# A new order of step 0 and of the weight pieces, and the first chunk's feed-forward tiles one at a time

### What is the reference?

```python
# x: (1, 4096, 256), 16 heads of 16; hidden 1024
h = layernorm(x)
q = h @ q_w.T + q_b
xd = conv(h, conv_w, stride 2, width 3, per channel) + conv_b    # 2048 keys
k, v = xd @ k_w.T + k_b, xd @ v_w.T + v_b
x = x + softmax(q k^T / 4) v @ out_w.T + out_b

def bitlinear(x, w):
    scale = clip(mean(abs(w), axis=1), 1e-5)
    return x @ (clip(round(w / scale), -1, 1) * scale).T
h = layernorm(x)
r = relu(bitlinear(h, w_fc) + gate * (h @ v.T @ fast_b.T @ u.T))
x = x + bitlinear(r * r, w_proj)
```

### What was edited?

The weight pieces get new steps. The value bias goes from step 3 to 45, "low" from 5 to 39, the first two sizes from 7 and 9 to 4 and 5, and the last piece from 55 to 51. The SP queue's loads of the first three rows of w_fc hang on ("size", 0) instead of on the value bias. The last other keys (3, 0) and (3, 1) are made in two halves, each followed by one search unit, and step 0 itself has no search unit in its own order any more. The first chunk's feed-forward tiles, two at a time in four steps before, are made over steps 57 to 62, and its projection moves from step 54 to 53. The copy of the first chunk's turned attention goes from VectorE to ScalarE.

```diff
-        WORK = ((3, "value_bias", 0), (5, "low", 0), (7, "size", 0), (9, "size", 1), (11, "w1", 0), (12, "size", 2),
-                (13, "w1", 1), (15, "size", 3), (17, "w1", 2), (19, "size", 4), (20, "w1", 3), (21, "size", 5),
-                (23, "w1", 4), (24, "size", 6), (27, "w1", 5), (28, "size", 7), (29, "w1", 6), (31, "w1", 7),
-                (32, "u", 0), (33, "half_size", 0), (35, "half_size", 1), (39, "w2", 0), (41, "w2", 1),
-                (43, "half_size", 2), (44, "ut", 0), (45, "half_size", 3), (47, "ut", 1), (49, "scale", 0),
-                (51, "w2", 2), (55, "w2", 3))
+        WORK = ((4, "size", 0), (5, "size", 1), (7, "w1", 0), (9, "size", 2), (11, "w1", 1), (12, "size", 3),
+                (15, "w1", 2), (17, "size", 4), (18, "zeros", 0), (19, "w1", 3), (20, "size", 5), (21, "size", 6),
+                (23, "w1", 4), (25, "size", 7), (27, "w1", 5), (28, "w1", 6), (29, "w1", 7), (30, "u", 0),
+                (31, "half_size", 0), (33, "half_size", 1), (35, "ut", 0), (36, "ut", 1), (37, "w2", 0),
+                (39, "low", 0), (41, "w2", 1), (43, "half_size", 2), (44, "half_size", 3), (45, "value_bias", 0),
+                (47, "scale", 0), (49, "w2", 2), (51, "w2", 3))
...
-        TAIL_STEPS = (53, 54, 57, 58, 59, 60, 61)
-        TAIL_STAGES = ("turn_attn", "project", "turn_x2", *range(FP))
+        TAIL = {52: ("turn_attn",), 53: ("project",), 56: ("turn_x2",), 57: (0,), 58: (1, 2), 59: (3,), 60: (4, 5),
+                61: (6,), 62: (7,)}
...
-            def other_keys(s, t):
+            def other_keys(s, t, half=None):
...
-                for k in range(KC):
+                for k in range(KC) if half is None else (half,):
...
-            other_keys(3, 0)
+            for k in range(KC):
+                other_keys(3, 0, k)
+                done = max_scores(done, done + 2)
             for step, (b, j) in enumerate(STEP):
                 at, end = (2 * goal[step] if step else done), 2 * goal[step + 1]
                 for gp in range(GP):
-                    if at < end:
+                    if at < end and step:
                         score_and_search(step, gp, at)
                         at += 2
                     else:
                         score_pair(step, gp)
                     if step == 0 and gp == 0:
-                        other_keys(3, 1)
-                        at = max_scores(at, at + 2)
+                        for k in range(KC):
+                            other_keys(3, 1, k)
+                            at = max_scores(at, at + 2)
                         values_of(7)
...
-                if stage == "turn_attn":
-                    i, bank = filled(("ta", FIRST))
-                    e.tensor_scalar(attnT[FIRST][:, :, :], bank.rearrange("p (k n) -> p k n", k=KC), 1.0, None,
-                                    ALU.mult).then_inc(s_emptied[i], 1)
-                elif stage == "project":
+                if stage == "project":
...
-            reduce_max(16, 19)
+            reduce_max(16, 20)
             lower_keys(3, 0)
-            reduce_max(19, 20)
+            reduce_max(20, 21)
             lower_keys(3, 1)
+            reduce_max(21, 22)
...
-                if step in tail_at and tail_at[step] == 0:
-                    pick_y(FIRST)
+                for stage in TAIL.get(step, ()):
+                    if stage == "turn_attn":
+                        turn_attn(FIRST)
+                    elif stage == 0:
+                        pick_y(FIRST)
...
-                if what == "value_bias":
+                if (what, n) == ("size", 0):
                     for f in range(AHEAD):
                         load_fc(f)
```

More of the change, by code:

```diff
@@ L345, in weight_uses @@
                     "w2": [("w2t", n // 2, n % 2)], "scale": [("scale",)]}.get(what, [])
-        TAIL_STEPS = (53, 54, 57, 58, 59, 60, 61)
-        TAIL_STAGES = ("turn_attn", "project", "turn_x2", *range(FP))
+        TAIL = {52: ("turn_attn",), 53: ("project",), 56: ("turn_x2",), 57: (0,), 58: (1, 2), 59: (3,), 60: (4, 5),
+                61: (6,), 62: (7,)}
         weights_at = {step: (what, n) for step, what, n in WORK}
-        tail_at = dict(zip(TAIL_STEPS, TAIL_STAGES))
         def tail_uses(c, stage):
-            return [("y", c)] * (stage == 0) + [tail_use(c, stage)]
+            return [("y", c)] * (stage == 0) + [tail_use(c, stage)] * (stage not in range(1, FT, 2))
         def tail_use(c, stage):
-            return {"turn_attn": ("ta", c), "project": ("o", c), "turn_x2": ("tx", c), "narrow": ("n", c)}.get(
-                stage, ("h", c, stage))
+            named = {"turn_attn": ("ta", c), "project": ("o", c), "turn_x2": ("tx", c)}
+            return named[stage] if stage in named else ("h", c, stage // 2)
         def units_of(b, slices):
@@ L392, in build_layer @@
                     table.lend(key)
-            if step in tail_at:
-                for key in tail_uses(FIRST, tail_at[step]):
+            for stage in TAIL.get(step, ()):
+                for key in tail_uses(FIRST, stage):
                     table.lend(key)
@@ L398, in build_layer @@
         for f in range(FP):
-            for key in tail_uses(LAST, f):
+            for key in tail_uses(LAST, 2 * f):
                 table.lend(key)
@@ L510, in direct_keys @@
                 ins.then_inc(s_projected, 1)
-            def other_keys(s, t):
+            def other_keys(s, t, half=None):
                 first, end, _, _ = TILES[t]
-                i, bank = lend(("rk", s, t))
+                i, bank = lend(("rk", s, t)) if half in (None, 0) else (USE["rk", s, t][0], banks[USE["rk", s, t][0]])
                 if s == 0 and t == 0:
                     e.wait_ge(s_const_k, 16)
-                for k in range(KC):
+                for k in range(KC) if half is None else (half,):
                     convolved(s, k)
@@ L520, in other_keys @@
                                    stop=(k == KC - 1))
-                ins.then_inc(s_filled[i], 1)
+                    if k == KC - 1:
+                        ins.then_inc(s_filled[i], 1)
             def values_of(pair):
@@ L743, in times_low, with widen @@
                 ins.then_inc(s_filled[i], 1)
-            def widen(c, fp):
-                if fp == 0:
+            def widen(c, tiles):
+                fp = tiles[0] // 2
+                if tiles[0] == 0:
                     times_low(c)
-                i, bank = lend(("h", c, fp))
-                if c == FIRST and fp == 0:
+                i, bank = lend(("h", c, fp)) if tiles[0] % 2 == 0 else (USE["h", c, fp][0], banks[USE["h", c, fp][0]])
+                if c == FIRST and tiles[0] == 0:
                     emptied(("w1", FT - 1))
                     emptied(("ut", 1))
-                for f in (2 * fp, 2 * fp + 1):
+                for f in tiles:
                     at = slice(f * P, (f + 1) * P)
@@ L761, in widen @@
                     ins = e.matmul(o, u_turned[:, at], y3[c][:, :], start=False, stop=True)
-                ins.then_inc(s_filled[i], 1)
+                if tiles[-1] % 2:
+                    ins.then_inc(s_filled[i], 1)
             def narrow(q, units, bank):
@@ L786, in tail @@
                 else:
-                    widen(FIRST, stage)
+                    widen(FIRST, (stage,))
             e.wait_ge(s_ident, 16)
@@ L863, in tensor @@
                     weights(*weights_at[step])
-                if step in tail_at:
-                    tail(tail_at[step])
+                for stage in TAIL.get(step, ()):
+                    tail(stage)
             for g in range(G):
@@ L883, in tensor @@
             for fp in range(FP):
-                widen(LAST, fp)
+                widen(LAST, (2 * fp, 2 * fp + 1))
             late_banks = [lend(("n", LAST, q)) for q in range(QT)]
@@ L1095, in tail @@
                         .then_inc(s_emptied[i], 1)
-                else:
+                elif stage != "turn_attn":
                     if stage == 0:
                         split_y(FIRST)
-                    hide(stage)
+                    if stage % 2:
+                        hide(stage // 2)
             def scale_first():
@@ L1184, in vector @@
             split_max(0)
-            reduce_max(16, 19)
+            reduce_max(16, 20)
             lower_keys(3, 0)
-            reduce_max(19, 20)
+            reduce_max(20, 21)
             lower_keys(3, 1)
+            reduce_max(21, 22)
             for step, (b, j) in enumerate(STEP):
-                reduce_max(goal[step], goal[step + 1])
+                if step:
+                    reduce_max(goal[step], goal[step + 1])
                 if j == BLOCK_STEPS[b] - LEAD and b + 1 < NB:
@@ L1585, in weights @@
                 if what == "low":
-                    j, k = USE["low",]
-                    e.wait_ge(s_filled[j], k + 1)
+                    split_low()
+                elif what == "zeros":
+                    for s in range(2):
+                        e.wait_ge(s_kout[s], STORES * 16)
```

(9 more changed lines are left out.)

### Where does the old version spend its time?

How to read it: one execution, slowest core, us unless ns; L and a number is a source line. 1 busy time by engine, 2 the same in 40 slices (tenths; PEclk the granted TensorE clock), 3 DMA queues, 4 the chain that set the end, 5 groups by cost and what they waited for, 6 DMA issues and landing times.

```text
span 312.0 us, 7431 instructions; the slowest of 8 cores (306.1 to 312.0 us)
## 1 busy us (share of the span) xinstructions
PE 284.3 (91%) x2349; PEld 164.9 (53%) x2349; DVE 232.3 (74%) x355; ACT 206.3 (66%) x407; POOL 116.9 (37%) x152
## 2 busy tenths in 40 slices
PE   3876999999977999998999999988999999898984
PEld 3732655535454554554555554544555554556974
DVE  1789987887786557898899998887889852581455
ACT  1168796333455447998989989877988868564061
POOL 8234550300000024888585581785268600200000
PEclk9999999999998558999999999999999999999999
DMA  5980356416697700000000002001000000000001
GB/s 129 328 284 34 83 161 169 97 34 145 176 196 139 151 1 3 9 28 4 19 18 21 2 3 67 4 3 41 28 4 0 2 3 2 2 2 2 1 34 36
DMA packets 13413, 19.24 MB, mean 62 GB/s; under 512 B 1920, under 2 KB 6848, under 8 KB 13376
## 3 DMA queue, kind: packets, MB, share of 16 engines
q1 hardware_dynamic: 13088, 18.69, 23.0%
q10 hardware_dynamic: 288, 0.08, 0.2%
HBM read 14.05 MB, written 4.46 MB: 59 GB/s over the span
## 4 chain that ended last, share of the span: by engine, by line
PE 58%; DVE 10%; issue 7%; DMA 6%; ACT 6%; POOL 5%; SPq 5%; DVEq 0%; POOLq 0%; ACTq 0%
PE bank L646 17%; PE bank L627 11%; PE wide L567 7%; PE bank L508 4%; DVE maxes L985 3%; ACT ring L1320 3%; DMA k_parts<-k_split 3%; DVE stats L903 2%; SPq L1685 2%; DMA gate_all<-gate 2%; DMA own<-x_own 2%; PE bank L532 2%; PE bank L519 2%; PE wide L609 1%; PE bank L609 1%
## 5 line engine op out<-in xcount | busy, mean ns | idle before, releaser
L985 DVE TENSOR_REDUCE maxes<-wide 128x2 f32<-128x1024 f32 x128 | 155.2, 1225 | 28.5 <-PE wide L567 27.2
L1320 ACT ACTIVATE ring<-bank 128x512 f32<-128x512 f32 x231 | 125.4, 598 | 32.4 <-PE bank L627 21.0
L567 PE MATMUL wide<-keys,queries 50*128 50x512 f32 x256 | 92.3, 468 | 0.0
L627 PE MATMUL bank<-queries,keys 50*128 50x256 f32 x432 | 84.1, 315 | 4.5 <-DVE maxes L985 2.7
L646 PE MATMUL bank<-ring,values 128*17 128x256 f32 x1008 | 82.2, 399 | 1.9 <-ACT oT L1326 0.7
L627 PEld LDWEIGHTS bank<-queries,keys 50*128 50x128 f32 x432 | 57.0, 195 | 46.9 <-issue 46.6
L567 PEld LDWEIGHTS wide<-keys,queries 50*128 50x128 f32 x256 | 45.0, 191 | 8.7 <-issue 8.7
L1493 POOL TENSOR_TENSOR rstd<-meanvar,half 128x4 f32<-128x4 f32 (+1 forms) x11 | 10.8, 978 | 54.2 <-DVE meanvar L911 54.2
L646 PEld LDWEIGHTS bank<-ring,values 128*17 128x17 f32 x1008 | 17.2, 96 | 20.4 <-issue 7.5
L1590 POOL MEMSET u_turned<- 128x1024 f32 x1 | 1.0, 956 | 51.7 <-PE bank L670 51.7
L1506 POOL TENSOR_TENSOR rden<-oT,inverse 128x8 f32<-128x8 f32 x7 | 11.6, 1661 | 22.1 <-ACT oT L1351 21.5
(11 more groups left out here) (192 smaller groups left out, 366.9 us busy)
## 6 DMA issues: line engine op xcount, KB each, us to landing
x_early<-x SPq DMA_DIRECT2D x4, 512.0 KB, 11.2
x_late<-x SPq DMA_DIRECT2D x4, 512.0 KB, 13.2
k_parts<-k_split SPq DMA_DIRECT2D x8, 256.0 KB, 3.9
keys<-k_parts SPq DMA_DIRECT2D x16, 128.0 KB, 4.1
keys<-k_parts SPq DMA_DIRECT2D x8, 256.0 KB, 5.3
k_parts<-k_split SPq DMA_DIRECT2D x8, 128.0 KB, 5.1
prep<-w_fc SPq DMA_DIRECT2D x8, 128.0 KB, 2.0
prep<-w_proj SPq DMA_DIRECT2D x2, 512.0 KB, 3.5
```

The source lines that it names most:

```text
L567: ins = e.matmul(wide[n % 2][:, half_rows * BANK:(half_rows + 1) * BANK], queries[rows, q // QT, hp, q % QT * P:(q % QT + 1) * P], keys[ro ...
L627: ins = e.matmul(bank[:, i * nq * P:(i + 1) * nq * P], keys[rows, hp, kt * P:(kt + 1) * P], queries[rows, q0 // QT, hp, :])
L985: e.tensor_reduce(maxes[:, BLOCKS[b][0], q, 2 * gp:2 * gp + 2, at], wide[n % 2][:, :].rearrange("p (j n) -> p j n", j=2), AX_X, ALU.max) \
L1320: e.activation(probs[n % RING], banks[USE["s", n][0]], ACT.Exp).then_inc(s_exp, 1)
```

### What were the times without the change?

| what | value |
|---|---|
| time, median of 3 runs | 315.05 us (313.53 to 335.33) |
| the profiled execution's own time | 313.49 us |
| its span, slowest core (6) | 312.0 us, mean granted clock 0.966 |
| its fastest core (5) | 306.1 us, mean granted clock 0.989 |
| TensorE busy | 284.3 us, 91% |
| VectorE busy | 232.3 us, 74% |
| ScalarE busy | 206.3 us, 66% |
| GpSimd busy | 116.9 us, 37% |
| half a step with search, spacing at granted clock 1.00 | 1.23 us |
| the same at granted clock 0.50 | 2.14 us |
| TensorE's wait for the first chunk's y | 0.9 us |
| TensorE waiting for the low-rank piece (core 5) | 1.1 us |
| time that the granted clock stood near 0.50, core 6 | from about 99.8 to 119.4 us |

### What was expected?

TensorE was taken to bound the kernel. About minus 1 us from early waits and low clock, and minus 0 to 1 us from the tail, gave 315.05 - 1.5 = 313.5 us, range 306.5 to 319.

### What happened to the run time?

New time over old: 1.0132, so slower.

| | before | after |
|---|---|---|
| time, median | 314.66 us (4 runs, 313.53 to 335.33) | 318.49 us (4 runs, 316.62 to 321.42) |
| ratio to before, 95% interval | | 1.0132 (1.0069 to 1.0195) |
| span of the slowest core | 312.0 us (core 6) | 316.7 us (core 1) |
| span of the fastest core | 306.1 us | 308.9 us |
| TensorE busy, slowest core | 284.3 us | 284.7 us |

What follows compares the result with a forecast made beforehand.

Steps and rivals of the forecast that it cites:

- two waits of TensorE would go: Steps 0 to 8: the change removes the 1.35 us wait for a maximum and the 2.00 us wait for late constants.
- the first size would wait in step 4: Step 4: ScalarE waits some 6 us for w_fc rows landing near 107 to 108 us; TensorE stands still 4 to 5 us.
- the score banks were taken to hide 1 to 2 us of the wait: Step 4: three score banks fill while ScalarE waits some 6 us, so TensorE stands still for only 4 to 5 us.
- a low stretch would follow the stop and cost 4 to 8 us: Behind TensorE's stop in step 4: a lower clock for 10 to 20 us, costing 4 to 8 us.
- the new tail would gain 0 to 1 us: First chunk's tail: finer tiles even out TensorE's steps but keep its work and the 0.9 us wait for y.
- the first of the two terms: Early steps, waits plus low clock: new loss 8 to 13 us against 11.6 us before, about minus 1 us.
- the second: First chunk's tail with finer tiles: minus 0 to 1 us.

### Why was the prediction wrong?

**The outcome.** The forecast was 313.5 us, a gain of 1.5 us; measured were 318.49 us against 314.66 us, 1.3 per cent slower. The time lies inside the range of 306.5 to 319 us, but the change went the other way. The main cause of the slowdown: the first weight size was put into step 4, ahead of the arrival of the w_fc rows. ScalarE waits 8.2 us for them, TensorE then 8.0 us for ScalarE, and the clock stays at 0.50 for 15 us of work behind it. The low clock is not what grew: it cost 8.3 us on the slowest core before and 6.4 us after. TensorE's waits here grew, from 3.35 to 8.0 us. With only the three w_fc loads issued ahead of the late constants and the last keys the kernel took 305.4 us, 13.1 us less, beside a before of 314.46 us; with the sizes moved to steps 8 and 9 it took 307.51 us; and the early size put alone into the kernel before made that 2.2 per cent slower (320.05 us).

**That two waits of TensorE would go: right.** The wait of 1.35 us for a maximum in step 0 and that of 2.00 us for the late constants aren't in the slowest core after; a wait of 0.65 us for an exponential is left in step 0. With the stall out of the way the whole change made the kernel 2.1 per cent faster than before (305.4 us). What the later value bias alone is worth was not measured. With the old step 0 put back into the kernel with late sizes, the wait of 1.36 us and a low stretch were there again and the time was 309.38 us instead of 307.51 us, a difference whose size the intervals leave open.

**That the first size would wait in step 4: right in kind, too small in size.** This is the main step that failed. The wait was put at 6 us for ScalarE and at 4 to 5 us for TensorE; measured were 8.2 and 8.0 us on the slowest core, and 6.0 to 9.2 us for TensorE over all eight. Three things made up the difference. First, the forecast's own numbers, an issue at 100.6 us and 7.7 us to landing, give 108.3 us and a wait of 7.3 us from 101 us on, not 6. Second, the rows came still later: the first block was issued at 101.15 us and took 8.8 us, so it landed near 110.0 us. Third, the score banks were taken to hide 1 to 2 us of the wait, which they do only at its beginning: ScalarE stopped at 101.8 us and TensorE at 103.1 us. At the end of the wait TensorE needs a freed bank, so the size and the first exponential come first, and it started at 111.1 us, 1.1 us after ScalarE. The head start was lost again.

The Trainium skill, DMA: Bandwidth & Descriptors, section "Queues, rings and completion order", says that each DMA engine takes its descriptors in the order of the ring. The traces agree as far as they go: issued behind eight loads of keys at 101.15 us the first rows took 8.8 us to land, and issued ahead of them at 92.56 us they took 4.0 us and were there when ScalarE came for them at 101.4 us.

**That a low stretch would follow the stop and cost 4 to 8 us: right.** The clock was at 0.50 for about 15.0 us of work. Half a step takes 2.14 us there instead of 1.23 us, so 15.0 x (1 - 1.23/2.14) = 6.4 us are lost. Stop and low clock together are 14.4 us, where 8 to 13 us had been put against the 11.6 us of before (3.35 us of waits and 8.3 us of low clock). Nearly all of the miss is the stop: with the 4.5 us of the forecast and the measured 6.4 us it would have been 10.9 us, and the change would still have gained 0.7 us here.

**That the new tail would gain 0 to 1 us: wrong in sign.** The new tail makes the first chunk's feed-forward tiles in six steps instead of four and its projection one step earlier. With the old tail put back (in the kernel that issues the loads first) the stretch from the maxima of step 46 to the last product with the values took 52.9 instead of 54.1 us, by the median of the eight cores. The projection used to stand between the turning of the last block's maxima and the scores that need them placed. Moved ahead of the turning, it no longer covers the transfer of the maxima, and TensorE waits 1.1 us for that transfer, and 0.65 us for VectorE's relu. Neither wait is there with the old tail. Smaller ones are, so the two waits are not the measure of the loss, and part of the 1.2 us has no cause shown.

**The sum with the measured terms.** 14.4 - 11.6 = 2.8 us. The stretch from the maxima of step 46 to the last product with the values took 52.7 us on the slowest core before and 54.0 us on the slowest after, 1.35 us more. Together this is 4.2 us. The slowest span grew by 4.7 us and the median time by 3.8 us. The forecast had minus 1 us for the first of the two terms and minus 0.5 us for the second.

### What carries over to other kernels?

A piece of side work that waits for a transfer must not be put into an in-order engine ahead of the work that TensorE lives on, unless the transfer is known to have landed at the new, faster schedule: a move that removes waits brings every later step nearer to its transfers, so read the time of landing against the new time of the step. A short reordering of the issues (three loads ahead of the rest) can be worth more than the whole change. And a long piece of independent work behind a small transfer may be what covers it: look at what stands between a transfer and its reader before moving it.

### What did the hardware show that was not expected?

A stop of 6 to 9 us cost the cores of one run very different amounts. Core 2 of the changed kernel stopped for 6.0 us and then worked at 0.50 for 3.8 us; core 1 stopped for 8.0 us and worked at 0.50 for 15.0 us, until 126 us. Their spans were 308.9 and 316.7 us, of which about 2 us were there before the stop: core 1 came to step 0 that much later. Core 2 by stretch:

```profile
105.00:110.00 5.00, 2.85 (x17) 1.58 (x17) 1.67 (x3) 3.20 (x9) 2.56 (x5) 0.50 0.04 13
110.00:115.00 5.00, 5.00 (x53) 2.33 (x51) 4.17 (x6) 3.84 (x9) 3.79 (x8) 0.91 0.00 1
```

The kernel's time is that of the slowest core, so one long stop with a long low stretch on a single core is enough to set it. And a short wait can be followed by a low clock: before the change core 0, whose only wait over 0.3 us between 84 and 95 us was the one of 1.35 us in step 0, had a clock of 0.57 from 90 to 95 us. Core 7 with the same wait stayed at 1.00 in that stretch and fell only with its next one, of 1.97 us. What decides between the two is not shown.
